# Transformer layer on eight cores: the first projection weights in four transfers each, and the third chunk's input transposed on TensorE

### What does this kernel compute?

```python
# x: (16, 2048, 1024) float32; 16 heads of 64; the FFN has 64 channels of 16 inner units
x = x + attn(layernorm(x))          # q, k, v = layernorm(x) @ W_qkv + b_qkv
                                    # query i sees its own key, the keys at distance 1, 2, 4, ...
                                    # and Fenwick neighbours; softmax; @ W_proj + b_proj
x = x + ffn(layernorm(x))           # s = x @ Win + bin; relu(s * W1 + b1) . W2 + b2; @ Wout + bout
```

### What was edited?

W_q, W_k and W_v come in four transfers each, two of the eight 128-row blocks in each, with a semaphore for each. Q and K of chunks 0 and 1 and three of four jobs of V of chunk 0 are summed in four (three) banks at once, two blocks at a time, as the pieces land; banks of the score and output accumulators are used for it. Chunk 2 is normed in the start-up, transposed by TensorE (its copies out of PSUM on VectorE), and its keys and the first four steps' scores stand between the pieces of V. Stage 0 begins at step 4; `bproj` moves from step 10 to 11; V of chunk 2 takes the places in stage 1 that its keys had. The x rows of chunk 2 and the bias row are loaded once W_q is in, no longer W_v; those of chunk 3 after the first transpose of `oT`, without a wait on W_proj. The warm-up matmuls go from 32 to 8, and the 3.47 us clearing of `qZ` moves behind chunk 1's norm. The diff, cut; left out are the bookkeeping of jobs and semaphores and the wait counts that follow from it.

```diff
-WARM = 32
+WARM = 8
...
+        def x1t(c):
+
+            return (xT2, 0) if c == 2 else (xT, (c % 2) * NDC * CH)
+
+        def x2t(c):
+
+            return (xT, 0) if c == 0 else (xT2, 0)
+
+        def first_banks(k, c):
+
+            if k == "X1":
+                return [[pool3[0], pool3[1]], [psc[1], po[:, 0:512]], []][c]
+            if k in ("Q", "K") and c == 0:
+                return [*pool3, psc[0]]
+            if (k in ("Q", "K") and c == 1) or (k, c) == ("V", 0):
+                return [*[po[:, b * 512:(b + 1) * 512] for b in range(3)], psc[1]][:3 if k == "V" else 4]
+            return []
+
         def bank_of(k, c, j):
+            if j < len(first_banks(k, c)):
+                return first_banks(k, c)[j]
             if k == "WO" and c == NIDX - 2 and j < 3:
                 return po[:, j * 512:(j + 1) * 512]
             return pool3[JOBNO[(k, c, j)] % 3]
...
-            sp.wait_ge(m_wv, 16)
+            sp.wait_ge(m_wq[3], 16)
             for i in range(TPC):
                 load_x(2, i)
             sp.dma_start(bpb[:, :], d_bproj.unsqueeze(0).broadcast_to([128, C])).then_inc(m_sm, 16)
-            sp.wait_ge(m_wp, 16)
-            for i in range(TPC):
-                load_x(3, i)
 
...
             def x2_t(c, i):
                 sp.wait_ge(m_n2, 2 * c + i + 1)
-                if c:
+                if c > 1:
                     sp.wait_ge(m_wi, c)
                 else:
-                    sp.wait_ge(m_bp, 2)
-                sp.dma_start_transpose(view(xT2, i * 128, (CH, NDC), (1, 128)),
+                    sp.wait_ge(m_v, 4 + 8 * c)
+                t, o = x2t(c)
+                sp.dma_start_transpose(view(t, o + i * 128, (CH, NDC), (1, 128)),
                                        xn2[:, i * C:(i + 1) * C]).then_inc(m_x2t[i], 16)
...
-                if ahead:
-                    for i in range(TPC):
+                for i in range(TPC):
+                    if n == 0:
+                        load_x(3, i)
+                    elif ahead:
                         x1_t(n + 2, i)
...
+            def qkv_part(w, p, m_in):
+
+                pool.dma_start(into(wqkv, 3 * C, w * C, (w + 1) * C)[:, 2 * p:2 * p + 2, :],
+                               by_dc(d_wqkv, w * C, (w + 1) * C)[:, 2 * p:2 * p + 2, :]).then_inc(m_in, 16)
+
             pool.dma_start(ident[:, :], d_ident).then_inc(m_id, 16)
-            pool.dma_start(into(wqkv, 3 * C, 0, C), by_dc(d_wqkv, 0, C)).then_inc(m_wq, 16)
-            pool.dma_start(into(wqkv, 3 * C, C, 2 * C), by_dc(d_wqkv, C, 2 * C)).then_inc(m_wk, 16)
+            for p in range(4):
+                qkv_part(0, p, m_wq[p])
+            for p in range(4):
+                qkv_part(1, p, m_wk[p])
             pool.dma_start(mask[:, :], d_mask).then_inc(m_mk, 16)
             pool.dma_start(eye[:, :], d_eye).then_inc(m_eye, 16)
-            pool.dma_start(into(wqkv, 3 * C, 2 * C, 3 * C), by_dc(d_wqkv, 2 * C, 3 * C)).then_inc(m_wv, 16)
+            for p in range(4):
+                qkv_part(2, p, m_wv[p])
...
-            dve.memset(qZ[:, :], 0.0)
-            dve.memset(view(vaug, 64, (SLOT, RING * TPC * H), (1, 1)), 1.0)
-            dve.memset(view(vaug, 65, (SLOT, RING * TPC * H), (1, 1)), 0.0)
-            dve.memset(view(po, 1024 + 4 * SLOT, (1, 2 * SLOT)), 1.0)
...
+            dve.memset(qZ[:, :], 0.0).then_inc(m_const)
             dve.wait_ge(m_col, 16)
-            dve.tensor_copy(view(xT2, 0, (128, NDC), (1, 128)), view(col, BV, (1, NDC), (0, 128))).then_inc(m_bvt)
+            dve.tensor_copy(view(hid, 0, (128, NDC), (1, 128)), view(col, BV, (1, NDC), (0, 128))).then_inc(m_bvt)
+            dve.wait_ge(m_const, 4)
             pad_first(0)
             pad_first(1)
+            for i in range(TPC):
+                ln1_stats(2, i)
+            for i in range(TPC):
+                ln1_norm(2, i)
+            for i in range(TPC):
+                dve.wait_ge(m_x1, 4 + i + 1)
+                dve.tensor_copy(view(xT2, i * 128, (CH, NDC), (1, 128)),
+                                bank_of("X1", 2, i)[:, :].bitcast(BF16).rearrange("p (d q) -> p d q", d=NDC)).then_inc(m_x1d)
...
+            act.activation(sct[:, 0:1], cst[:, 2:3], AF.Copy)
             ln1_rstd(0)
             for i in range(TPC):
                 x1_copy(0, i)
             ln1_rstd(1)
-            for j in range(3):
-                q_copy(0, j)
             for i in range(TPC):
                 x1_copy(1, i)
-            q_copy(0, 3)
+            act.wait_ge(m_col, 16)
+            for c in range(2):
+                for j in range(4):
+                    q_copy(c, j)
+            ln1_rstd(2)
+            for c in range(2):
+                for j in range(4):
+                    k_copy(c, j)
+            act.wait_ge(m_const, 3)
+            k_copy(2, 0)
+            exp_p(0)
+            exp_p(1)
+            k_copy(2, 1)
+            k_copy(2, 2)
+            exp_p(2)
+            exp_p(3)
+            k_copy(2, 3)
             for j in range(4):
-                q_copy(1, j)
-            for j in range(4):
-                k_copy(0, j)
-            k_copy(1, 0)
-            act.wait_ge(m_const, 3)
+                v_copy(0, j)
...
+            def first_qk(kind, m_done, w0, c, p):
+
+                for j in range(4):
+                    b = bank_of(kind, c, j)
+                    if kind == "K" and p == 0:
+                        pe.wait_ge(m_qe, 8 * c + 2 * j + 2)
+                    for k in range(2):
+                        for d in (2 * p, 2 * p + 1):
+                            w = d * 3 * C + w0 + (2 * j + k) * 128
+                            x0 = (c * NDC + d) * CH
+                            t = pe.matmul(b[:, k * CH:(k + 1) * CH], wqkv[:, w:w + 128], xT[:, x0:x0 + CH],
+                                          start=(k == 0 and d == 0), stop=(k == 1 and d == NDC - 1))
+                    if p == 3:
+                        t.then_inc(m_done)
+
+            def first_v(p):
+
+                for j in range(3):
+                    i, g = j // 2, j % 2
+                    b = bank_of("V", 0, j)
+                    if p == 0:
+                        pe.wait_ge(m_ke, 8 + 2 * j + 2)
+                    for d in (2 * p, 2 * p + 1):
+                        w = d * 3 * C + 2 * C + g * 512
+                        t = pe.matmul(b, xT[:, d * CH + i * 128:d * CH + i * 128 + 128], wqkv[:, w:w + 512],
+                                      start=(d == 0), stop=(d == NDC - 1))
+                    if p == 3:
+                        t.then_inc(m_v)
...
+                if j == 0 and c == 2:
+                    pe.wait_ge(m_x1d, 2)
+                elif j == 0:
+                    pe.wait_ge(m_x1t[0], 16 * (c - 2))
+                    pe.wait_ge(m_x1t[1], 16 * (c - 2))
+                xt, o = x1t(c)
...
-            pe.wait_ge(m_wq, 16)
-            for j in range(3):
-                q(0, j)
+            for p in range(2):
+                pe.wait_ge(m_wq[p], 16)
+                first_qk("Q", m_q, 0, 0, p)
             for i in range(TPC):
                 x1(1, i)
-            q(0, 3)
-            for j in range(4):
-                q(1, j)
-            pe.wait_ge(m_wk, 16)
-            for j in range(4):
-                k(0, j)
-            k(1, 0)
+            pe.wait_ge(m_wq[2], 16)
+            first_qk("Q", m_q, 0, 0, 2)
+            pe.wait_ge(m_x1e, 4)
+            for p in range(3):
+                first_qk("Q", m_q, 0, 1, p)
+            pe.wait_ge(m_wq[3], 16)
+            first_qk("Q", m_q, 0, 0, 3)
+            first_qk("Q", m_q, 0, 1, 3)
+            for p in range(4):
+                pe.wait_ge(m_wk[p], 16)
+                first_qk("K", m_k, C, 0, p)
+                first_qk("K", m_k, C, 1, p)
+            for i in range(TPC):
+                x1(2, i)
             pe.wait_ge(m_const, 3)
+            pe.wait_ge(m_wv[0], 16)
+            first_v(0)
+            k(2, 0)
+            scores(0)
+            scores(1)
+            k(2, 1)
+            pe.wait_ge(m_wv[1], 16)
+            first_v(1)
+            k(2, 2)
+            scores(2)
+            scores(3)
+            pe.wait_ge(m_wv[2], 16)
+            first_v(2)
+            k(2, 3)
+            pe.wait_ge(m_wv[3], 16)
+            first_v(3)
+            v(0, 3)
...
-                    if s not in (2, 10) and S >= 2:
+                    if S < 8:
+                        for u in {4: (0,), 5: (1, 2), 6: (3,), 7: (4, 5)}[S]:
+                            pv(u)
+                    elif s not in (2, 10):
                         pv(S - 2)
...
-                    if n == 0 and s == 1:
-                        k(1, 1)
-                    if n == 0 and s == 2:
-                        pe.wait_ge(m_wv, 16)
-                        v(0, 0)
-                        v(0, 1)
-                        k(1, 2)
-                    if n == 0 and s == 4:
-                        k(1, 3)
-                    if n == 0 and s in (5, 6):
-                        v(0, s - 3)
```

(80 more changed lines are left out.)

47 lines of the change are left out of this document (20 added, 27 removed).

### What does the profiler show before the change?

The page is one execution under the profiler, slowest core; times in us unless marked ns, Lnnn a source line. Parts: engine busy times, 40 slices in busy tenths (PEclk is TensorE's granted clock), DMA queues, the critical chain, the costliest instruction groups (busy, mean ns, idle before and its releaser), DMA issues.

```text
span 673.8 us, 18495 instructions; the slowest of 8 cores (670.8 to 673.8 us)
## 1 busy us (share of the span) xinstructions
PE 635.6 (94%) x5978; PEld 445.1 (66%) x5978; DVE 486.7 (72%) x816; ACT 379.3 (56%) x897; POOL 344.0 (51%) x469
## 2 busy tenths in 40 slices
PE   1999699999999999999999999999999999999895
PEld 1685276676767777676767667676767767676453
DVE  4314558787786978889686767677687978886876
ACT  2254255747475665647565575757565574746544
POOL 4000344355276685869764041427356585989500
PEclk9999899999999999999999999999999999999996
DMA  8999922544444353354545446354544444433323
GB/s 183 169 166 202 161 48 49 97 125 80 157 81 144 91 96 121 71 156 80 141 95 95 142 97 140 70 152 95 158 80 116 106 60 147 96 95 48 87 57 141
DMA packets 142188, 75.74 MB, mean 112 GB/s; under 512 B 129359, under 2 KB 129487, under 8 KB 142096
## 3 DMA queue, kind: packets, MB, share of 16 engines
q1 hardware_dynamic: 136368, 65.58, 41.1%
q0 software_dynamic: 5728, 8.98, 8.9%
HBM read 35.29 MB, written 16.78 MB: 77 GB/s over the span
## 4 chain that ended last, share of the span: by engine, by line
PE 73%; DMA 10%; DVE 6%; issue 4%; another core or an unknown queue 3%; ACT 3%; SPq 1%; POOL 1%; DVEq 0%; ACTq 0%; POOLq 0%
PE p_job L936 27%; PE p_job L1029 13%; PE p_job L952 12%; DMA s_wqkv<-wqkv 7%; PE p_sc L970 7%; PE p_o L990 4%; PE p_o L1020 3%; DVE s_ebuf L467 3%; DMA s_oT<-s_obuf 3%; PE p_job L1101 2%; PE p_o L1009 2%; ACT s_pm L719 1%; PE p_job L1066 1%; PE p_job L1084 1%
## 5 line engine op out<-in xcount | busy, mean ns | idle before, releaser
L404 POOL TENSOR_TENSOR s_tmp<-s_vaug,s_sct 128x264 bf16<-128x264 bf16 x248 | 166.8, 706 | 180.7 <-PE p_o L1020 179.1
L936 PE MATMUL p_job<-s_xT,s_wqkv 128*128 128x256 bf16 x2048 | 242.6, 273 | 0.9 <-ACT s_qT L692 0.7
L475 DVE TENSOR_TENSOR s_pm<-s_pm,s_mask 128x512 bf16<-128x512 bf16 (+1 forms) x256 | 141.0, 552 | 122.3 <-ACT s_pm L719 120.7
L936 PEld LDWEIGHTS p_job<-s_xT,s_wqkv 128*128 128x128 bf16 x2048 | 194.7, 98 | 25.5 <-issue 2.3
L719 ACT ACTIVATE s_pm<-p_sc 128x512 bf16<-128x512 f32 (+1 forms) x256 | 147.8, 581 | 61.2 <-PE p_o L990 47.1
L381 POOL TENSOR_TENSOR s_x<-s_x,s_bpb 128x256 f32<-128x256 f32 x128 | 103.1, 839 | 107.3 <-DVE s_bpb L580 69.1
L952 PE MATMUL p_job<-s_wqkv,s_xT 128*128 128x512 bf16 x512 | 120.7, 379 | 1.0 <-DVE s_x L513 0.9
L1029 PE MATMUL p_job<-s_wproj,s_oT 128*128 128x512 bf16 x480 | 114.7, 382 | 4.4 <-DMA s_oT<-s_obuf 4.4
L970 PE MATMUL p_sc<-s_qZ,s_kT 128*128 128x256 bf16 x496 | 95.9, 273 | 1.2 <-ACT s_pm L719 1.1
L692 ACT ACTIVATE s_qT<-p_job,s_col 128x256 bf16<-128x256 f32 x128 | 53.6, 470 | 68.8 <-PE p_job L936 66.9
L952 PEld LDWEIGHTS p_job<-s_wqkv,s_xT 128*128 128x128 bf16 x512 | 46.9, 97 | 47.5 <-issue 1.6
(11 more groups left out here) (113 smaller groups left out, 515.4 us busy)
## 6 DMA issues: line engine op xcount, KB each, us to landing
s_x<-x SPq DMA_DIRECT2D x32, 512.0 KB, 3.9
y<-s_x SPq DMA_DIRECT2D x31, 512.0 KB, 3.1
s_qZ<-s_qT SPq DMA_DIRECT2D x60, 128.0 KB, 2.9
s_wqkv<-wqkv POOLq DMA_DIRECT2D x3, 2048.0 KB, 34.8
s_wproj<-wproj POOLq DMA_DIRECT2D x1, 2048.0 KB, 64.7
s_xT<-s_xn SPq DMA_TRANSPOSE x59, 3.1
s_bpb<-bproj SPq DMA_DIRECT2D x1, 512.0 KB, 15.8
y<-s_x SPq DMA_DIRECT2D x2, 256.0 KB, 2.1
```

Of the source, the lines that this page charges most:

```text
L404: pool.tensor_mul(far_set(t, j, w0, 4 * SLOT), vaug[:, v0 + w0:v0 + w0 + 4 * SLOT], view(sct, (t % TPC) * 48 + j * 16 + 4 * g, (1, 4), (0, ...
L475: dve.tensor_tensor(pm[:, p0:p0 + w], pm[:, p0:p0 + w], mask[:, 0:w], OP.min).then_inc(m_mask)
L936: t = pe.matmul(b[:, k * CH:(k + 1) * CH], wqkv[:, w:w + 128], xT[:, x0:x0 + CH], start=(k == 0 and d == 0), stop=(k == 1 and d == NDC - 1))
```

### How fast was the old version?

| what | before |
|---|---|
| time, median of 3 runs | 676.92 us (674.74 to 736.54) |
| profiled execution | 675.35 us; spans of its cores 670.8 to 673.8 us |
| PE (TensorE matmul) busy | 635.6 us, 94% of the span |
| VectorE, ScalarE, GpSimd busy | 486.7, 379.3, 344.0 us |
| PE share of the chain that ended last | 73%; DMA 10%, of that `s_wqkv<-wqkv` 7% |
| DMA engines | 16.78 MB written, 35.29 MB read from HBM |
| landing of W_q, W_k, W_v, W_proj after issue | 22.5, 34.8, 46.1, 64.7 us; issued at 2.3, 3.2, 5.2, 6.0 us |

### What happened to the run time?

The kernel needs nearly the same time, 0.4% more.

The kernel after takes 679.06 us (median of 7 runs, 677.57 to 679.68) against 676.92 us; the ratio to the kernel before is 1.004, 95% interval 1.0026 to 1.0054. It is slower by 0.4%, some 2.7 us; the forecast was 668 us. Ratios compare only executions in which neither half of the chip fell to a lower TensorE clock, as it did in the one of 736.54 us; so they differ a little from a quotient of the medians.

The account below looks back on a forecast made before the run. PE was taken to bound the kernel past the first 100 us; 13 or 14 us won in the start-up, less 1 for transposes and about 4 of new waits, left about 8: 668 us, between 661 and 674.5.

Parts of the forecast that it names:

- 13 to 14 us of PE's lost time: Start-up: Q 5 to 6 us earlier in effect, 2.2 + 3.0 us of waits and 2.8 us of low clock gone.
- 1 us of transposes: Start-up: about 1 us of added PE work to transpose chunk 2, taken off the gain.
- 4 us of new waits: Start-up: about 4 us lost as K waits for Q's bank copies, Q copies for qZ's padding, V for K's copies.
- what the start-up gives PE back is kept to the end: Past the first 100 us PE bounds the kernel, busy 41.91 of 42.00 us, so start-up gains last.
- the way to the other side: Stage 1 without its keys, and bank hand-overs, bound by exponential, mask and value steps; W_v delayed; ends near 678 us.
- The term for `bproj`: End of start-up: PE reaches bproj after W_proj lands; 2.2 + 3.0 us of waits and 2.8 us of low clock go.

### Why was the prediction wrong?

The forecast was 668 us, a gain of about 8 us: 13 to 14 us of PE's lost time won in the start-up, less 1 us of transposes and 4 us of new waits, all of it kept to the end because PE bounds the later stages. The kernel took 679.06 us, 0.4% more than before.

**The start-up did nearly as much extra work as forecast, but did not end earlier.** Q began at 18.43 us (forecast 17.5, before 25.09), and the kernel reached the second tile's normalization 0.3 us later than before (92.5 against 92.2 us, mean of eight cores) with 7.1 us more of projections done, the keys of chunk 2. That is 6.8 us won in work, where about 8 us of time had been forecast. With the keys put back where they had been, the same normalization came at 90.6 us, 1.6 us earlier than before (one execution each, not run beside each other). The 4 us set aside for new waits came out at 4.3 us on core 5, in part by luck: 1.25 us are of the kind that had been named (the copies of Q), and 3.00 us stand before `bproj` and had not been named. The Trainium skill, "Perfetto Trace Analysis", section "DMA Optimizations", says that splitting DMAs into smaller chunks may let some work start sooner; the start of Q 6.7 us earlier agrees, since all of W_q had landed only at 24.8 us before; that 24 warm-up matmuls fewer stand ahead of it is part of it too.

**The step that failed is "what the start-up gives PE back is kept to the end", and here lies the main cause.** The forecast had PE bound everything past the first 100 us, so that work done earlier would be time saved later. The 6.8 us consist of key projections taken out of stage 1, and stage 1 (here the time from the second tile's normalization to the fourth's) hardly got shorter: 37.1 us after, 37.5 us before, with 7.1 us of PE's work gone. A PE that is busy for 37.3 of 37.4 us (core 5) looked like the only bound of that stage. It was that busy because the projection jobs filled the time in which the rest of a step (normalized outputs, masks, the small hops of the FFN) was under way; without the keys PE was busy for 30.9 of 35.9 us.

Putting the keys back shows it from the other side. On one chip, with V of chunk 2 at the places of the kernel before in both, the kernel took 1.0015 of the time before (0.9995 to 1.0035) with the keys in the start-up and 0.9975 (0.9951 to 0.9999) with the keys in stage 1: 2.7 us less. In the start-up the keys cost 2.7 us up to the second normalization (93.3 against 90.6 us); in stage 1 they gave back 0.6 us (36.9 against 37.5). PE's idle time moved with them: 5.2 us in the start-up (from 15 us on) and 5.3 in stage 1 with the keys early, 8.4 and 0.9 with the keys late (means of eight cores).

This is the way to the other side that the prediction named and priced at 678 us, and took as the exception: a stage 1, thinned of its keys, in which a chain of other engines' steps holds PE, and W_v delayed by the earlier x loads. PE did idle there (though it waited for normalized outputs and steps of the FFN more than for exponentials and masks), and W_v did come later. W_q was whole at 24.8 us before and at 25.0 after, but W_k at 37.6 and 44.3, W_v at 51.2 and 58.1, and W_proj at 70.3 and 70.8 us (means of eight cores); the x rows of chunk 2, which the early keys need, and the bias row are now loaded in between. So part of the waiting that the keys filled was made by the change itself: with the keys back in stage 1, PE waited 3.0 us for pieces of W_v. That the x rows are the cause is read from the times; a kernel with the keys in stage 1 and the x rows loaded late, as before, was not run.

What holds PE in stage 1 once the keys are gone? TensorE's waits there, core 5 of the kernel after, 90 to 130 us:

```profile
PE p_o L1064 <- DVE s_obuf L521: 2.5, 2, 1.8
PE p_job L1149 <- ACT s_sdup L785: 0.9, 1, 0.9
PE p_job L1168 <- ACT s_sdup L795: 0.8, 1, 0.8
PE p_o L1083 <- DVE s_ebuf L503: 0.4, 1, 0.4
```

They add up to 4.6 of the 5.0 us: hops from PE to VectorE or ScalarE and back. The largest is a hand-over: the next tile's value matmuls may not write the output accumulator (`p_o`) before VectorE has normalized the last tile's values out of it. Two runs narrow it down. With V of chunk 2 moved from steps 7, 8, 9 and 12 to steps 10, 11, 12 and 15, the stretches kept their lengths (15.9 and 21.0 us up to and from the third normalization, against 15.8 and 21.3) and the waits moved to the steps left bare. With a fifth of VectorE's work in the stage taken out (22.0 instead of 27.2 us busy), it took 36.8 against 37.0 us. So it is not where the V jobs stand, and how much VectorE does counts for little; what is left is the length of the chains of operations that wait for each other, read from the waits and not tested by itself. A second output accumulator, which would take the largest wait away, was not tried. The Trainium skill, "Perfetto Trace Analysis", section "Optimization Strategies", advises to optimize the engines that block the critical path when the matmul engine waits; taking work from VectorE, the engine named by the largest wait, did not help here.

**The low clock took part of what was left.** On the two cores of the kernel after where the granted clock stayed at 1.00 in the second part of stage 1, the stage took 36.0 us; on the six others, at 0.86 to 0.93 between 106 and 130 us, 37.0 to 37.8. In the kernel before and in the one with the keys put back, where PE idled for less than 1 us of the stage (mean of eight cores), the clock stayed at 1.00 on all eight; so the lowered clock came with the idle time, though not on every core.

**The term for `bproj` failed as well.** The prediction struck out 2.2 us of waiting for W_proj, 3.0 for the transposed output and 2.8 of low clock. The first two went, and of the low clock the 1.3 us of the first output projection (1.89 instead of 3.22 us). But `bproj` had moved from step 10 to step 11, behind the value matmuls of step 8, which wait for the first normalization: PE stood still for 3.00 us on every core, where before `bproj`, after a wait of 0.4 to 3.2 us for W_proj, had filled that gap, and on four of the eight cores `bproj` still took some 5.3 us at a lowered clock. The prediction read the change of step in the diff and gave it no price. With `bproj` put back at step 10 alone the wait was gone, `bproj` took 3.6 us everywhere, the second normalization came 2.0 us earlier, and the time fell to 0.9972 of the kernel before (0.9953 to 0.9991). In two kernels on one chip that differ in this step alone, both with V of chunk 2 late, it is worth 3.0 us (0.9971 against 1.0015). The term was also too large from the start: the 5.30 us of `bproj` before were those of the slowest core, and on six of the eight cores it took 3.61 us.

**The sum of the parts, and what stays open.** In means of the eight cores, one execution each: 0.3 us more up to the second normalization, 0.4 us less in stage 1, and 1.8 us more from the fourth normalization to the last (519.2 before, 520.9 after). That is 1.7 us of the 2.7 by which the runs differ. Against the forecast, 10.7 us were missing (8 of gain and 2.7 of loss): 1.2 in the start-up, `bproj`'s wait included, 6.7 in stage 1, 1.8 behind it, and 1.0 that the traces don't show. The last part appears in every variant run here (520.7 to 521.8 us), and so does PE's idle time in it (11.7 to 12.2 us, 10.1 before), with the keys or `bproj` put back as without; so neither of the two makes it by itself. There is only one trace of the kernel before to read it against, and it was not run beside most of the variants. Some 0.4 us of it falls in stage 2, where TensorE now waits 0.3 to 0.6 us for the second transposed FFN input; core 4 of the kernel after:

```profile
149.62 0.39 PE L1141 MATMUL p_job<-s_win,s_xT 128*128 128x64 bf16 x8 [0.55 <-DMA s_xT<-s_xn]
```

The rest is spread over several stages in amounts of 0.1 to 0.4 us, and its cause is open. Both repairs in one kernel, `bproj` at step 10 and the keys in stage 1, were not tried; if their 3.0 and 2.7 us added up, which is an estimate, the kernel would take some 0.993 of the time before, 4 to 5 us less, still short of the 8 forecast.

### What carries over to other kernels?

A stage in which one engine is busy all the time is not shown to be bound by it alone: before counting work taken out of it as time, look at how long the stage's dependent hops take without that filler, because work moved into another stage's waits is only worth what the stage it leaves can give back, less what it costs where it goes. When loads are moved ahead, look at what they push back. When a diff moves a job across a wait, even by one step, price that wait. And read a term of the sum on several cores: one core's low clock is not the kernel's.

### What did the runs show of the hardware that was not expected?

In the kernel after, waits of at most 1.84 us each, 4.1 to 5.0 us in all over stage 1 by core, went with a lowered TensorE clock on six of eight cores and not on the other two, though all ran the same program at nearly the same times: a granted clock of 0.86 to 0.93 in the 24 us from 106 us on, against 1.00. The same 16 matmuls of `bproj` took 3.61 us on four cores and up to 5.30 on the others behind the same wait of 3.00 us.
